# Linear attention as one unrolled pipeline over eight chunks, in a kernel of a four-layer transformer

## The chip, the cores and the metric

The kernel is one launch on one core of a Trainium2 chip. The metric is device time in microseconds (us); the time before is 7062.12 us, the median of three runs (7061.61 to 7062.69). A core has five engines that run side by side and meet at semaphores: TensorE (PE in the profile, PEld for its weight loads), VectorE (DVE), ScalarE (ACT), GpSimd (POOL) and SyncE (SP, which issues the transfers).

## The reference

Eight blocks run one after the other on a state of 4096 tokens by 128, kept in fast memory as `x_tok` (tokens on partitions) and, transposed, as `xT`. After each comes a layer norm. The change is in the third block, linear attention over four sequences of 1024 tokens, with 16 heads of 8:

```python
def _L1_attn_ref(x, Wq, Wk, Wv, Wo):
    Q = x @ Wq; K = x @ Wk; V = x @ Wv             # then split in heads
    Qf = elu(Qh) + 1.0
    Kf = elu(Kh) + 1.0
    Kv = jnp.einsum('bhlm,bhln->bhmn', Kf, Vh)     # one 8x8 state per head and sequence
    K1 = jnp.sum(Kf, axis=2)
    num = jnp.einsum('bhlm,bhmn->bhln', Qf, Kv)
    den = jnp.einsum('bhlm,bhm->bhl', Qf, K1) + EPS
    out = num / den[..., None]
    return out.transpose(0, 2, 1, 3).reshape(B, L, D) @ Wo
```

The block's output is added to its input. All is in float32.

## The kernel before

`transformer` calls the stages in order; each is a block of five instruction lists, one for each engine, with a barrier behind it. There is no scheduler: each engine runs its list in the written order, and an instruction that waits for a semaphore holds up all that stand behind it on its engine.

`linear_attention` is a loop over the four sequences (`Fori`, a real loop on each engine). In a sequence there are two parts.

The first takes the keys in four pairs of 128 tokens. GpSimd copies the pair of `xT` into `xs` (L836), TensorE projects it into keys and values in `p_kv` (`project`, L848), VectorE takes the minimum with zero (`low`, L905), ScalarE copies the values to `v` (L892) and takes the exponential of `low` (L893), VectorE makes the key features `kf` = max(k, 0) + exp(min(k, 0)) (L910), and TensorE adds kf'v up in `p_sum` (`gather`, L858). `p_kv`, `xs`, `low`, `kf` and `v` have two buffers. A column of ones in `v` gives the sum of the key features as well. Then VectorE keeps the blocks of `p_sum` that belong to one head: `kv` (L915) and `k1` (L916). These two are the sequence's state.

The second takes the queries in two chunks of 512 tokens: TensorE projects (L870), VectorE, ScalarE and VectorE make the features `qf` (L921, L896, L924), TensorE makes the numerators `p_num` (L874) and the denominators `p_den` (L875), VectorE adds 1e-6 (L927), inverts (L929) and multiplies (`mixed`, L932), TensorE projects with `wo` (L879), and VectorE adds the result to `x_tok` (L935). All of these tiles have one buffer, and on every engine the steps of a chunk stand in this order, one chunk behind the other, and the next sequence's keys behind both.

Of the kernel before, what the change touches and what calls it, by code (L numbers as in the profile page):

```python
# [10 lines left out]
ALU = mybir.AluOpType  # L11
ACT = mybir.ActivationFunctionType
AX = mybir.AxisListType

P = 128
# [775 lines left out]
def linear_attention(nc, g):  # L791
    with Phase(nc, "lin") as ph:
# [3 lines left out]
        same_head = ph.sb("same_head", [P, P])  # L796
        xs = ph.sb("xs", [P, 2, 2 * P])
# [14 lines left out]
        s_in, s_ones = ph.sem("in"), ph.sem("ones")  # L812
        s_xs, s_kvp, s_low, s_exp = ph.two("xs"), ph.two("kvp"), ph.two("low"), ph.two("exp")
        s_kf, s_v, s_used = ph.two("kf"), ph.two("v"), ph.two("used")
        s_tot, s_kv = ph.sem("tot"), ph.sem("kv")
        s_q, s_qlow, s_qexp, s_qf = ph.sem("q"), ph.sem("qlow"), ph.sem("qexp"), ph.sem("qf")
        s_nd, s_eps, s_rec, s_mix, s_y, s_res = (ph.sem(n) for n in ("nd", "eps", "rec", "mix", "y", "res"))
        PAIRS = TB // 2
        with nc.Block() as block:
# [9 lines left out]
            @block.gpsimd  # L829
            def _(pool):  # L830
                pool.memset(v[:], 1.0).then_inc(s_ones, 1)
                with pool.Fori(0, BATCH) as b:
                    for t in range(PAIRS):
                        s, n = t % 2, t // 2
                        pool.wait_ge(s_kvp[s], b * 2 + n)
                        pool.tensor_copy(xs[:, s, :], g.xT[:, bass.ds(b * SEQ + t * 2 * P, 2 * P)]).then_inc(s_xs[s], 1)  # L836

            @block.tensor
            def _(pe):
                pe.wait_ge(s_in, 80)  # L840
                with pe.Fori(0, BATCH) as b:
                    def project(t):
                        s, n = t % 2, t // 2
                        pe.wait_ge(s_xs[s], b * 2 + (n + 1))
                        pe.wait_ge(s_kf[s], b * 2 + n)
                        pe.wait_ge(s_v[s], b * 2 + n)
                        for i in range(2):
# [2335 lines left out]
```

## Time and profile before

| what | value |
|---|---|
| median of three runs | 7062.12 us |
| profiled execution | 7060.65 us, of which its span is 7058.9 us |
| busy in the span: TensorE, VectorE, ScalarE, GpSimd | 85%, 70%, 49%, 43% |
| mean granted clock of TensorE | 0.935 |
| linear attention: its first transfer is issued, its last result ends | 1478.38, 1628.13 us |

Times in the profile count from the span's start. The granted clock is the share of 2.4 GHz that TensorE was given: 0.50 is 1.2 GHz. A float32 matmul is two passes in the trace, so the counts of TensorE's rows are twice those in the code. The duration of a group of matmuls is to the end of its last, and the next group can start a little before that.

### The profile page before, as it was taken

What the parts mean: (1) busy time and instruction counts of PE and PEld (TensorE: products, weight loads), DVE (VectorE), ACT (ScalarE), POOL (GpSimd) and SP (SyncE); (2) the same over time, 40 slices, a digit from 0 to 9 for tenths busy, and PEclk for the clock granted to TensorE, in tenths of its full rate; (3) what the DMA queues carried; (4) which work ended last, traced back from release to release, by engine and by line L of the source; (5) the groups of instructions that cost most, each with busy time, mean ns of one, the idle gap of its engine ahead of it and who ended that gap; (6) DMA issues with size and microseconds to landing.
All of it is one profiled execution on the core that took longest, in us unless ns stands there. A gap on an engine that the chain in (4) does not pass through costs nothing. (4 is left out here: it accounts for less than half of the span.)

```text
span 7058.9 us, 223926 instructions
## 1 busy us (share of the span) xinstructions
PE 5993.4 (85%) x85514; PEld 3980.4 (56%) x85514; DVE 4926.6 (70%) x8518; ACT 3470.1 (49%) x5724; POOL 3052.2 (43%) x1935
## 2 busy tenths in 40 slices
PE   7999999762998987759988997899799879978995
PEld 4666666531675665536654664566466546655663
DVE  4888888347113664568967995898589769967985
ACT  4888888321333553235544553555355445534552
POOL 0000000000001000258856883888388568847882
PEclk8999999775999997879999999999999999999998
DMA  4000000000000000023322332233233223322332
GB/s 144 19 17 18 19 19 19 16 2 3 21 0 9 3 3 2 5 61 73 74 70 62 74 74 60 70 74 71 62 72 74 72 60 74 74 65 67 74 72 58
DMA packets 383744, 335.75 MB, mean 48 GB/s; under 512 B 176103, under 2 KB 270602, under 8 KB 382218
## 3 DMA queue, kind: packets, MB, share of 16 engines
q1 hardware_dynamic: 383370, 330.53, 18.6%
q8 instruction: 264, 4.33, 0.3%
q14 instruction: 110, 0.90, 0.0%
HBM read 79.39 MB, written 50.34 MB: 18 GB/s over the span
## 5 line engine op out<-in xcount | busy, mean ns | idle before, releaser
L2715 POOL TENSOR_TENSOR loc_rnorm<-loc_floor,minus_half 128x16 f32<-128x16 f32 x384 | 1118.2, 2912 | 278.7 <-DVE loc_floor L2529 257.1
L2389 PE MATMUL loc_p_w<-layer_wqkv,loc_sT 128*128 128x512 f32 x2304 | 1178.7, 621 | 14.2 <-DVE loc_part L2516 13.6
L2707 POOL TENSOR_TENSOR loc_rot<-loc_rot,loc_part 128x512 f32<-128x512 f32 x768 | 970.1, 1283 | 120.2 <-DVE loc_part L2516 120.2
L2514 DVE TENSOR_TENSOR loc_rot<-loc_p_w,layer_table 128x512 f32<-128x512 f32 x768 | 527.8, 687 | 331.8 <-ACT loc_square L2618 287.3
L496 DVE CUSTOM_DVE_ANT_0 att_biased<-att_p_s,time_bias 128x1024 f32<-128x1024 f32 x512 | 625.7, 1222 | 176.0 <-PE att_p_s L428 99.3
L2618 ACT ACTIVATE loc_square<-loc_p_w 128x512 f32<-128x512 f32 x768 | 436.6, 593 | 491.9 <-PE loc_p_w L2389 491.1
L546 ACT ACTIVATE att_probs<-att_biased,att_least 128x1024 f32<-128x1024 f32 x512 | 590.5, 1153 | 177.7 <-DVE att_least L496 168.5
L437 PE MATMUL att_p_t<-ident,att_probs 128*128 128x128 f32 x4096 | 564.8, 275 | 26.6 <-DVE att_pT L504 14.8
L437 PEld LDWEIGHTS att_p_t<-ident,att_probs 128*128 128x128 f32 x4096 | 469.0, 141 | 168.5 <-issue 59.5
L2389 PEld LDWEIGHTS loc_p_w<-layer_wqkv,loc_sT 128*128 128x128 f32 x2304 | 367.6, 193 | 277.8 <-ACT loc_v L2626 121.5
L2516 DVE TENSOR_TENSOR loc_part<-loc_p_w,layer_table 128x512 f32<-128x512 f32 x768 | 523.1, 681 | 0.0
L2722 POOL TENSOR_TENSOR loc_qn<-loc_rot,loc_rnorm 128x1024 f32<-128x1024 f32 x192 | 488.9, 2546 | 35.0 <-POOL loc_rnorm L2715 31.2
L583 POOL COPY att_v<-v_all 128x64 f32 (+1 forms) x64 | 15.2, 238 | 1124.7 <-PE att_p_o L449 1124.7
L2523 DVE TENSOR_REDUCE loc_power<-loc_square 128x8 f32<-128x512 f32 x768 | 477.6, 664 | 0.0
L2626 ACT ACTIVATE loc_v<-loc_p_w 128x512 f32<-128x512 f32 x384 | 229.6, 598 | 466.8 <-PE loc_p_w L2389 466.8
L2456 PEld LDWEIGHTS loc_p_x<-layer_wo,loc_oT 128*128 128x128 f32 x3072 | 367.7, 196 | 150.7 <-ACT loc_oT L2606 146.2
L2606 ACT ACTIVATE loc_oT<-loc_p_x 128x512 f32<-128x512 f32 x384 | 209.7, 594 | 465.6 <-PE loc_p_x L2395 465.6
L2456 PE MATMUL loc_p_x<-layer_wo,loc_oT 128*128 128x128 f32 x3072 | 402.9, 286 | 9.5 <-ACT loc_oT L2606 9.5
L2442 PE MATMUL loc_p_o<-loc_vw,loc_pT 64*32 64x64 f32 x24576 | 340.7, 225 | 47.6 <-issue 42.5
L504 DVE COPY att_pT<-att_p_t 128x512 f32<-128x512 f32 x512 | 351.0, 686 | 2.7 <-PE att_p_t L437 2.7
L2442 PEld LDWEIGHTS loc_p_o<-loc_vw,loc_pT 64*32 64x32 f32 x24576 | 288.6, 105 | 101.1 <-issue 83.6
L428 PE MATMUL att_p_s<-att_k,att_q 72*128 (+1 forms) x1024 | 323.2, 397 | 13.4 <-DMA att_k<-k_terms 12.9
(412 smaller groups left out, 11918.9 us busy)
## 6 DMA issues: line engine op xcount, KB each, us to landing
loc_vw<-loc_v SPq DMA_DIRECT2D x3060, 64.0 KB, 2.0
layer_rows<-mirror SPq DMA_DIRECT2D x388, 32.0 KB, 1.7
mirror<-x_tok SPq DMA_DIRECT2D x192, 64.0 KB, 1.6
layer_chunk<-mirror SPq DMA_DIRECT2D x96, 128.0 KB, 2.4
mirror<-x_tok SPq DMA_DIRECT2D x48, 256.0 KB, 2.3
layer_wqkv<-in_L_ffn_Wqkv SPq DMA_DIRECT2D x7, 1536.0 KB, 8.0
q_terms<-prj_parts SPq DMA_DIRECT2D x24, 384.0 KB, 3.2
att_q<-q_terms SPq DMA_DIRECT2D x64, 144.0 KB
```

The source lines that it names most:

```text
L437: mm = pe.transpose(p_t[n][:, j * P:(j + 1) * P], probs[:, t % 2, kt * P:(kt + 1) * P], g.ident[:])
L496: dve.tensor_tensor_reduce(biased[:, t % 2, :], p_s[t % 2][:], g.time_bias[:, TB - 1 - t:TB - 1 - t + SEQ], 1.0, -NEG, ALU.add, ALU.min, l ...
L546: act.activation(probs[:, t % 2, :], biased[:, t % 2, :], ACT.Exp, bias=least[:, t % 2:t % 2 + 1], scale=-1.0)\
L2389: pe.matmul(p_w[n % 2][:], sT[:, s, :], wqkv[:, m * CH:(m + 1) * CH], start=True, stop=True).then_inc(s_w, 1)
L2442: mm = pe.matmul(p_o[h][w * WINDOW:(w + 1) * WINDOW, pair * LOCAL_DH:(pair + 1) * LOCAL_DH], pT[rows, pair, w * WINDOW:(w + 1) * WINDOW], ...
L2456: mm = pe.matmul(p_x[0][:, 0:D], oT[:, pair, :], wo[:, pair, :], start=(pair == 0), stop=(pair == PAIRS - 1))
L2514: dve.tensor_tensor(rot[:, m], x, cos.to_broadcast([P, HH, LOCAL_DH]), ALU.mult)
L2516: dve.tensor_tensor(part[:, m].rearrange("p h (a d) -> p h a d", a=2), swapped, sin.rearrange("p b (a d) -> p b a d", a=2).to_broadcast([P ...
L2523: dve.tensor_reduce(power[:, m * HH:(m + 1) * HH], square[:, m], AX.X, ALU.add).then_inc(s_red, 1)
L2707: pool.tensor_tensor(rot[:, m], rot[:, m], part[:, m], ALU.add).then_inc(s_add, 1)
L2715: pool.tensor_tensor(rnorm[:, half], floor_[:, half], g.minus_half[:, 0:LOCAL_HEADS], ALU.pow).then_inc(s_pow, 1)
L2722: pool.tensor_tensor(qn[:], rot[:, 0:2].rearrange("p a h d -> p (a h) d"), across(rnorm[:, 0:LOCAL_HEADS], LOCAL_DH), ALU.mult).then_inc(s ...
```

## The change

The loop over sequences is gone on every engine. The stage is written out as one list over 16 pairs of keys and eight chunks of queries (`PAIRS` is now 16, `PER` = 4 pairs a sequence, `AHEAD` = 6 pairs ahead of the first multiply).

- `kv`, `k1`, `qf`, `den`, `mixed` and `p_y` have two buffers each. `p_q`, `p_num` and `p_den` have one, as before. The semaphores that there were for each buffer are one each now.
- The addition of 1e-6 is moved from VectorE to ScalarE (`denominators`, `Identity` with a bias tile `eps`), which reads `p_den` and writes `den`. The reciprocal writes to a tile of its own, `over`.
- TensorE makes the denominators ahead of the numerators, and those of chunk c + 1 ahead of the output projection of chunk c.
- Behind chunk c's multiply and ahead of its result VectorE has the minima and features of two pairs of keys of later sequences, those of chunk c + 2's queries, and, where a sequence's fourth pair is among them, its state.

The core of the diff:

```diff
+    PAIRS = NT // 2
+    PER = TB // 2
+    AHEAD = 6
...
+        eps = ph.sb("eps", [P, 1])
...
-        kv = ph.sb("kv", [P, D])
-        k1 = ph.sb("k1", [P, D])
+        kv = ph.sb("kv", [P, 2, D])
+        k1 = ph.sb("k1", [P, 2, D])
...
-        qf = ph.sb("qf", [P, CH])
-        den = ph.sb("den", [P, CH])
-        mixed = ph.sb("mixed", [P, CH])
+        qf = ph.sb("qf", [P, 2, CH])
+        den = ph.sb("den", [P, 2, CH])
+        over = ph.sb("over", [P, CH])
+        mixed = ph.sb("mixed", [P, 2, CH])
...
-        p_q, p_num, p_den, p_y = (ph.ps(n, [P, CH]) for n in ("q", "num", "den", "y"))
+        p_q, p_num, p_den = (ph.ps(n, [P, CH]) for n in ("q", "num", "den"))
+        p_y = [ph.ps(f"y{i}", [P, CH]) for i in range(2)]
...
-                with pool.Fori(0, BATCH) as b:
-                    for t in range(PAIRS):
-                        s, n = t % 2, t // 2
-                        pool.wait_ge(s_kvp[s], b * 2 + n)
-                        pool.tensor_copy(xs[:, s, :], g.xT[:, bass.ds(b * SEQ + t * 2 * P, 2 * P)]).then_inc(s_xs[s], 1)
+                pool.memset(eps[:], 1e-6).then_inc(s_eps, 1)
+                for pair in range(PAIRS):
+                    if pair > 1:
+                        pool.wait_ge(s_kvp, pair - 1)
+                    pool.tensor_copy(xs[:, pair % 2, :], g.xT[:, pair * 2 * P:(pair + 1) * 2 * P]).then_inc(s_xs, 1)
...
+                def project(pair):
+                    s = pair % 2
+                    pe.wait_ge(s_xs, pair + 1)
+                    if pair > 1:
+                        pe.wait_ge(s_kf, pair - 1)
+                        pe.wait_ge(s_v, pair - 1)
+                    for i in range(2):
+                        mm = pe.matmul(p_kv[s][:, i, :], xs[:, s, i * P:(i + 1) * P], wkv[:], start=True, stop=True)
+                    mm.then_inc(s_kvp, 1)
+
+                def gather(pair):
+                    s, b, t = pair % 2, pair // PER, pair % PER
+                    pe.wait_ge(s_kf, pair + 1)
+                    pe.wait_ge(s_v, pair + 1)
+                    if t == 0 and b > 0:
+                        pe.wait_ge(s_kv, b * 2)
+                    for i in range(2):
+                        mm = pe.matmul(p_sum[:], kf[:, s, i, :], v[:, s, i, :],
+                                       start=(t == 0 and i == 0), stop=(t == PER - 1 and i == 1))
+                    mm.then_inc(s_used, 1)
+
+                def queries(c):
+                    if c > 0:
+                        pe.wait_ge(s_qf, c)
+                    pe.matmul(p_q[:], wq[:], g.xT[:, c * CH:(c + 1) * CH], start=True, stop=True).then_inc(s_q, 1)
+
+                def mix(c):
+                    b = c // 2
+                    pe.wait_ge(s_qf, c + 1)
+                    pe.wait_ge(s_kv, b * 2 + 2)
+                    if c > 0:
+                        pe.wait_ge(s_den, c)
+                        pe.wait_ge(s_mix, c)
+                    pe.matmul(p_den[:], k1[:, b % 2, :], qf[:, c % 2, :], start=True, stop=True)
+                    pe.matmul(p_num[:], kv[:, b % 2, :], qf[:, c % 2, :], start=True, stop=True).then_inc(s_nd, 1)
+
+                def output(c):
+                    pe.wait_ge(s_mix, c + 1)
+                    if c > 1:
+                        pe.wait_ge(s_res, c - 1)
+                    for i in range(4):
+                        mm = pe.matmul(p_y[c % 2][:, i * D:(i + 1) * D], mixed[:, c % 2, i * P:(i + 1) * P], wo[:],
+                                       start=True, stop=True)
...
+                project(0)
+                project(1)
+                queries(0)
+                for pair in range(AHEAD):
+                    gather(pair)
+                    project(pair + 2)
+                    if pair == 1:
+                        queries(1)
+                    if pair == 3:
+                        queries(2)
+                        mix(0)
+                for c in range(NCH):
+                    if c + 1 < NCH:
+                        mix(c + 1)
+                    output(c)
+                    for pair in (2 * c + AHEAD, 2 * c + AHEAD + 1):
+                        if pair < PAIRS:
+                            gather(pair)
+                        if pair + 2 < PAIRS:
+                            project(pair + 2)
+                    if c + 3 < NCH:
+                        queries(c + 3)
...
+                def denominators(c):
+                    act.wait_ge(s_nd, c + 1)
+                    if c > 1:
+                        act.wait_ge(s_rec, c - 1)
+                    act.activation(den[:, c % 2, :], p_den[:], ACT.Identity, bias=eps[:]).then_inc(s_den, 1)
+
+                act.wait_ge(s_ones, 1)
+                act.wait_ge(s_eps, 1)
+                for pair in range(AHEAD):
+                    values(pair)
+                    if pair in (1, 3):
+                        query_exps(pair // 2)
+                denominators(0)
+                for c in range(NCH):
+                    for pair in (2 * c + AHEAD, 2 * c + AHEAD + 1):
+                        if pair < PAIRS:
+                            values(pair)
+                    if c + 2 < NCH:
+                        query_exps(c + 2)
+                    if c + 1 < NCH:
+                        denominators(c + 1)
...
-                        dve.tensor_scalar(den[:], p_den[:], 1e-6, None, ALU.add).then_inc(s_eps, 1)
-                        dve.wait_ge(s_eps, c + 1)
-                        dve.reciprocal(den[:], den[:]).then_inc(s_rec, 1)
-                        dve.wait_ge(s_rec, c + 1)
-                        dve.wait_ge(s_y, c)
-                        dve.tensor_tensor(mixed[:], p_num[:], den[:], ALU.mult).then_inc(s_mix, 1)
...
+                def state(b):
+                    dve.wait_ge(s_used, b * PER + PER)
+                    if b > 1:
+                        dve.wait_ge(s_nd, (b - 1) * 2)
+                    dve.tensor_tensor(kv[:, b % 2, :], p_sum[:, 0:D], same_head[:], ALU.mult).then_inc(s_kv, 1)
+                    dve.tensor_scalar(k1[:, b % 2, :], same_head[:], p_sum[:, D:D + 1], None, ALU.mult).then_inc(s_kv, 1)
...
+                def mixing(c):
+                    dve.wait_ge(s_den, c + 1)
+                    if c > 0:
+                        dve.wait_ge(s_mix, c)
+                    dve.reciprocal(over[:], den[:, c % 2, :]).then_inc(s_rec, 1)
+                    dve.wait_ge(s_rec, c + 1)
+                    if c > 1:
+                        dve.wait_ge(s_y, c - 1)
+                    dve.tensor_tensor(mixed[:, c % 2, :], p_num[:], over[:], ALU.mult).then_inc(s_mix, 1)
+
+                def result(c):
+                    dve.wait_ge(s_y, c + 1)
+                    x = g.x_tok[:, c * 4:(c + 1) * 4, :]
+                    dve.tensor_tensor(x, p_y[c % 2][:].rearrange("p (i d) -> p i d", i=4), x, ALU.add).then_inc(s_res, 1)
+
+                dve.wait_ge(s_in, 80)
+                for c in range(AHEAD // 2):
+                    lows(2 * c)
+                    lows(2 * c + 1)
+                    if c < 2:
+                        query_lows(c)
+                    features(2 * c)
+                    features(2 * c + 1)
+                    if c < 2:
+                        query_features(c)
+                    if c == 1:
+                        state(0)
+                for c in range(NCH):
+                    mixing(c)
+                    pairs = [pair for pair in (2 * c + AHEAD, 2 * c + AHEAD + 1) if pair < PAIRS]
+                    for pair in pairs:
+                        lows(pair)
+                    if c + 2 < NCH:
+                        query_lows(c + 2)
+                    for pair in pairs:
+                        features(pair)
+                    if c + 2 < NCH:
+                        query_features(c + 2)
+                    if pairs and pairs[-1] % PER == PER - 1:
+                        state(pairs[-1] // PER)
+                    result(c)
```

TensorE's list before: the end of a sequence's keys and its first chunk, up to the output projection. `lin_p_kv` is a pair's keys and values, `lin_p_sum` the state's sum, `lin_p_q`, `lin_p_num`, `lin_p_den` and `lin_p_y` queries, numerators, denominators and the output.

```order
L848 MATMUL lin_p_kv<-lin_wkv,lin_xs 128x256 x2
L858 MATMUL lin_p_sum<-lin_v,lin_kf 128x129 x4
L870 ISA
L870 MATMUL lin_p_q<-xT,lin_wq 128x512
L874 MATMUL lin_p_num<-lin_qf,lin_kv 128x512
L875 MATMUL lin_p_den<-lin_qf,lin_k 128x512
L879 MATMUL lin_p_y<-lin_wo,lin_mixed 128x128 x4
```

TensorE's list now, the piece of one chunk (c = 1) from the query projection ahead of it on.

```order
L867 MATMUL lin_p_q<-xT,lin_wq 128x512
L876 MATMUL lin_p_den<-lin_qf,lin_k 128x512
L877 MATMUL lin_p_num<-lin_qf,lin_kv 128x512
L884 MATMUL lin_p_y<-lin_wo,lin_mixed 128x128 x4
L860 MATMUL lin_p_sum<-lin_v,lin_kf 128x129 x2
L850 MATMUL lin_p_kv<-lin_wkv,lin_xs 128x256 x2
L860 MATMUL lin_p_sum<-lin_v,lin_kf 128x129 x2
L850 MATMUL lin_p_kv<-lin_wkv,lin_xs 128x256 x2
```

Two gathers and two projections of keys now stand behind each output projection, and denominators and numerators of the next chunk ahead of it.

VectorE's list before, from a sequence's state to the first chunk's result, with what each instruction waits for.

```order
L915 TENSOR_TENSOR lin_kv<-lin_p_sum,lin_same_head 128x128 [waits lin_nd,lin_used1,lin_used0]
L916 TENSOR_SCALAR lin_k<-lin_same_head,lin_p_sum 128x128
L921 TENSOR_SCALAR lin_qlow<-lin_p_q 128x512 [waits lin_qexp,lin_q]
L924 SCALAR_TENSOR_TENSOR lin_qf<-lin_p_q,lin_qexp 128x512 [waits lin_nd,lin_qexp]
L927 TENSOR_SCALAR lin_den<-lin_p_den 128x512 [waits lin_nd]
L929 RECIPROCAL lin_den<-lin_den 128x512 [waits lin_eps]
L932 TENSOR_TENSOR lin_mixed<-lin_p_num,lin_den 128x512 [waits lin_y,lin_rec]
L935 ISA [waits lin_y]
L935 TENSOR_TENSOR x_tok<-lin_p_y,x_tok 128x512
```

VectorE's list now, chunk 0.

```order
L990 RECIPROCAL lin_over<-lin_den 128x512 [waits lin_den]
L994 TENSOR_TENSOR lin_mixed<-lin_p_num,lin_over 128x512 [waits lin_rec]
L955 TENSOR_SCALAR lin_low<-lin_p_kv 128x256 [waits lin_exp,lin_kvp] x2
L977 TENSOR_SCALAR lin_qlow<-lin_p_q 128x512 [waits lin_qexp,lin_q]
L963 SCALAR_TENSOR_TENSOR lin_kf<-lin_p_kv,lin_expd 128x256 [waits lin_used,lin_v,lin_exp] x2
L983 SCALAR_TENSOR_TENSOR lin_qf<-lin_p_q,lin_qexp 128x512 [waits lin_nd,lin_qexp]
L970 TENSOR_TENSOR lin_kv<-lin_p_sum,lin_same_head 128x128 [waits lin_used]
L971 TENSOR_SCALAR lin_k<-lin_same_head,lin_p_sum 128x128
L999 TENSOR_TENSOR x_tok<-lin_p_y,x_tok 128x512 [waits lin_y]
```

Eight instructions stand between the multiply (L994) and the result (L999), the last two of them, the state, only in chunks 0, 2 and 4; the addition is gone from the list.

## Rows read from the trace of the kernel before

**Rows 1.** Stretches of the stage: each engine's busy us, then PEclk, DMA share, GB/s.

```profile
1478.00:1628.00 150.00, 82.65 (x240) 47.31 (x240) 69.26 (x88) 21.30 (x45) 6.90 (x17) 0.71 0.01 2
...
1496.00:1500.00 4.00, 0.93 (x3) 0.10 (x1) 3.00 (x2) 0.00 (x0) 0.00 (x0) 1.00 0.00 0
1500.00:1504.00 4.00, 2.17 (x9) 2.17 (x10) 1.74 (x2) 0.00 (x0) 0.00 (x0) 0.55 0.00 0
...
1524.00:1528.00 4.00, 2.92 (x13) 1.47 (x12) 1.73 (x6) 0.99 (x4) 0.40 (x1) 1.00 0.00 0
```

**Rows 2.** Groups by line, 1470 to 1630 us: busy, mean ns, idle before.

```profile
L929 DVE RECIPROCAL lin_den<-lin_den 128x512 f32<-128x512 f32 x8 | 26.8, 3353 | 0.3
...
L905 DVE TENSOR_SCALAR lin_low<-lin_p_kv 128x256 f32<-128x256 f32 x16 | 6.7, 421 | 13.3 <-PE lin_p_kv L848 13.2
...
L927 DVE TENSOR_SCALAR lin_den<-lin_p_den 128x512 f32<-128x512 f32 x8 | 5.5, 692 | 26.0 <-PE lin_p_den L875 26.0
...
L896 ACT ACTIVATE lin_qexp<-lin_qlow 128x512 f32<-128x512 f32 x8 | 5.0, 629 | 64.2 <-DVE lin_qlow L921 64.2
```

**Rows 3.** Timeline, first chunk: start, duration, instruction, idle before it.

```profile
1491.20 0.71 PE L858 MATMUL lin_p_sum<-lin_v,lin_kf 128*128 128x129 f32 x4 [0.80 <-DVE lin_kf L910]
...
1492.01 0.29 DVE L915 TENSOR_TENSOR lin_kv<-lin_p_sum,lin_same_head 128x128 f32<-128x128 f32 x1 [0.86 <-PE lin_p_sum L858]
1492.22 0.28 DVE L916 TENSOR_SCALAR lin_k<-lin_same_head,lin_p_sum 128x128 f32<-128x128 f32 x1
...
1494.95 1.12 PE L874 MATMUL lin_p_num<-lin_qf,lin_kv 128*128 128x512 f32 x2 [2.17 <-DVE lin_qf L924]
...
1495.91 1.02 PE L875 MATMUL lin_p_den<-lin_qf,lin_k 128*128 128x512 f32 x2
...
1501.08 0.69 DVE L932 TENSOR_TENSOR lin_mixed<-lin_p_num,lin_den 128x512 f32<-128x512 f32 x1
...
1501.83 2.08 PE L879 MATMUL lin_p_y<-lin_wo,lin_mixed 128*128 128x128 f32 x8 [4.90 <-DVE lin_mixed L932]
...
1504.07 0.69 DVE L935 TENSOR_TENSOR x_tok<-lin_p_y,x_tok 128x512 f32 x1 [2.30 <-PE lin_p_y L879]
```

**Rows 4.** Timeline, the stage's last result.

```profile
1627.44 0.69 DVE L935 TENSOR_TENSOR x_tok<-lin_p_y,x_tok 128x512 f32 x1 [2.29 <-PE lin_p_y L879]
```

**Rows 5.** Timeline, ScalarE: the table load, and a later stage's operation with bias.

```profile
1478.99 1.28 ACT L892 ACT_TABLE_LOAD   x1 [0.87 <-POOL lin_v L831]
...
3738.50 0.69 ACT L2921 ACTIVATE gff_gate<-gff_p_g,layer_b 128x512 f32<-128x512 f32 x1 [2.76 <-PE gff_p_g L2954]
```

**Rows 6.** Timeline, TensorE groups at the higher clock.

```profile
1443.83 1.16 PE L776 MATMUL bin_p_out<-bin_w2T,bin_hidden 128*128 128x128 f32 x8
...
1488.39 1.03 PE L848 MATMUL lin_p_kv<-lin_wkv,lin_xs 128*128 128x256 f32 x4
```

**Rows 7.** Timeline, TensorE groups at the lower clock.

```profile
1482.39 3.75 PE L848 MATMUL lin_p_kv<-lin_wkv,lin_xs 128*128 128x256 f32 x8 [5.66 <-DMA lin_same_head<-in_c_same_head]
...
1486.14 1.00 PE L858 MATMUL lin_p_sum<-lin_v,lin_kf 128*128 128x129 f32 x4
...
1579.80 2.08 PE L874 MATMUL lin_p_num<-lin_qf,lin_kv 128*128 128x512 f32 x2 [2.17 <-DVE lin_qf L924]
1581.67 1.92 PE L875 MATMUL lin_p_den<-lin_qf,lin_k 128*128 128x512 f32 x2
```

**Rows 8.** Waits: engine, line, releaser: us in total, times, longest.

```profile
PE lin_p_y L879 <- DVE lin_mixed L932: 39.2, 8, 4.9
...
PE loc_p_o L2442 <- issue: 42.5, 24, 2.3
PE loc_p_s L2421 <- issue: 37.0, 42, 1.6
...
PE mla_p_x L1397 <- issue: 3.4, 1, 3.4
```

**Rows 9.** Timeline, TensorE at the turn of the loop: the second sequence's first keys.

```profile
1517.93 3.36 PE L848 MATMUL lin_p_kv<-lin_wkv,lin_xs 128*128 128x256 f32 x8
```

More of the change, by code:

```diff
@@ new lines, in output @@
+                def output(c):
[5 more added lines that the diff above has]
+                                       start=True, stop=True)
+                    mm.then_inc(s_y, 1)
+                pe.wait_ge(s_in, 80)
+                project(0)
+                project(1)
@@ L883, in _, with values @@
             @block.scalar
             def _(act):
-                with act.Fori(0, BATCH) as b:
-                    for t in range(PAIRS):
-                        s, n = t % 2, t // 2
-                        act.wait_ge(s_low[s], b * 2 + (n + 1))
-                        if t == 0:
-                            act.wait_ge(s_ones, 1)
-                        act.wait_ge(s_used[s], b * 2 + n)
-                        act.activation(v[:, s, :, 0:D], p_kv[s][:, :, D:2 * D], ACT.Copy).then_inc(s_v[s], 1)
-                        act.activation(expd[:, s], low[:, s], ACT.Exp).then_inc(s_exp[s], 1)
-                    for n in range(2):
-                        act.wait_ge(s_qlow, b * 2 + (n + 1))
-                        act.activation(qexp[:], qlow[:], ACT.Exp).then_inc(s_qexp, 1)
+                def values(pair):
+                    s = pair % 2
+                    act.wait_ge(s_low, pair + 1)
+                    if pair > 1:
+                        act.wait_ge(s_used, pair - 1)
+                    act.activation(v[:, s, :, 0:D], p_kv[s][:, :, D:2 * D], ACT.Copy).then_inc(s_v, 1)
+                    act.activation(expd[:, s], low[:, s], ACT.Exp).then_inc(s_exp, 1)
@@ new lines, in lows, with features @@
+                def lows(pair):
+                    s = pair % 2
+                    dve.wait_ge(s_kvp, pair + 1)
+                    if pair > 1:
+                        dve.wait_ge(s_exp, pair - 1)
+                    dve.tensor_scalar(low[:, s], p_kv[s][:, :, 0:D], 0.0, None, ALU.min).then_inc(s_low, 1)
+                def features(pair):
+                    s = pair % 2
+                    dve.wait_ge(s_exp, pair + 1)
+                    dve.wait_ge(s_v, pair + 1)
+                    if pair > 1:
+                        dve.wait_ge(s_used, pair - 1)
+                    dve.scalar_tensor_tensor(out=kf[:, s], in0=p_kv[s][:, :, 0:D], scalar=0.0, in1=expd[:, s],
+                                             op0=ALU.max, op1=ALU.add).then_inc(s_kf, 1)
@@ new lines, in query_features @@
+                def query_features(c):
+                    dve.wait_ge(s_qexp, c + 1)
+                    if c > 1:
+                        dve.wait_ge(s_nd, c - 1)
+                    dve.scalar_tensor_tensor(out=qf[:, c % 2, :], in0=p_q[:], scalar=0.0, in1=qexp[:],
+                                             op0=ALU.max, op1=ALU.add).then_inc(s_qf, 1)
+                def mixing(c):
+                    dve.wait_ge(s_den, c + 1)
+                    if c > 0:
+                        dve.wait_ge(s_mix, c)
+                    dve.reciprocal(over[:], den[:, c % 2, :]).then_inc(s_rec, 1)
+                    dve.wait_ge(s_rec, c + 1)
+                    if c > 1:
+                        dve.wait_ge(s_y, c - 1)
+                    dve.tensor_tensor(mixed[:, c % 2, :], p_num[:], over[:], ALU.mult).then_inc(s_mix, 1)
```

84 lines of the change are left out of this document (10 added, 74 removed).

## The prediction

> **What bounds the stage now.** Only the linear attention stage is touched, so I began with the table of stretches [rows 1]. The stage lies in the 150 us from 1478 to 1628 of a span of 7058.9 us. VectorE is busy for 69.26 us of them and TensorE for 82.65 us, at a mean granted clock of 0.71; that is, it is often at the lower of its levels, 1.2 GHz, and not at 2.4 GHz. No engine fills the stage, so a chain of waits does. The groups by line [rows 2] name it: eight reciprocals take 26.8 us, and before the addition ahead of each (L927) VectorE sits idle for 26.0 us in total, for lin_p_den from TensorE. The timeline then shows the chain link by link [rows 3]. Once the query features are there, TensorE makes numerator and denominator (1494.95 to 1496.93), VectorE adds, inverts and multiplies until 1501.77, TensorE projects from 1501.83, and VectorE adds the result at 1504.07. TensorE has nothing to do from 1496.93 to 1501.83. The multiply of the first chunk begins at 1501.08 and the last result ends at 1627.44 + 0.69 = 1628.13 [rows 3, 4]: 127.05 us for what follows the first reciprocal.
>
> **What goes.** Eight additions of 0.69 us (5.5 us, rows 2) leave VectorE. In each is now one ScalarE instruction with a bias from memory. ScalarE's row of that size with such a bias is 0.69 us, and the group without one 0.63 us [rows 2, 5]; I take 0.69. It runs while VectorE works on keys, after the denominator matmul, so outside the fill it costs nothing. It would cost if ScalarE came to it late: in a chunk it has two copies, three exponentials and this, below 3.5 us in a cycle of over 8.
> The other thing to go is the order: keys, queries and features of later chunks stand between a chunk's multiply and its result, where VectorE used to wait for the projection; and TensorE's key matmuls stand behind the projection, beside the next reciprocal.
>
> **What a chunk costs now.** I count from one multiply's start to the next's. Take TensorE at 2.4 GHz first.
> - Multiply 0.69, then TensorE starts at 0.75 (1501.08 to 1501.83, rows 3) with denominator and numerator of the next chunk: 1.92 until the next group can start, 1.98 until they end (1494.95 to 1496.93, rows 3).
> - Output projection, eight passes: 1.16 at this clock (the nearest row, the stage before's group of eight of the same shape [rows 6]), 2.08 at the lower one [rows 3]; and 0.16 from there to VectorE's addition (2.24 less 2.08, rows 3). So the result can start at 0.75 + 1.92 + 1.16 + 0.16 = 3.99.
> - Meanwhile VectorE does two minima and two feature operations of 0.42 and two query operations of 0.69 [rows 2, 3]: 0.69 + 1.68 + 1.38 and some 0.3 of gaps and of waiting for ScalarE's exponentials make 4.0. Both come at the same moment.
> - Result 0.69 and a gap of 0.04, reciprocal with its gap 3.38 (3.35, rows 2). Cycle: 3.99 + 0.73 + 3.38 = **8.1 us**.
> Every second chunk (0, 2 and 4) VectorE also forms the next sequence's state, ahead of the result in its queue. This wait is new. It is for two gathers that stand on TensorE behind the output projection, with one key projection between them. Gather 0.58 and projection 0.98 in a row (0.71 and 1.03 on their own, rows 3, 6): the second gather starts at 3.83 + 0.58 + 0.98 = 5.39, the state 0.81 after it (1491.20 to 1492.01) and it is done 0.50 later (1492.22 + 0.28) at 6.7. Queued behind are the result and the next reciprocal, so the cycle is 6.7 + 0.73 + 3.38 = **10.8 us**. In chunk 4 no key projection is left: 9.9.
> At the end of such a cycle TensorE has been idle since 3.83 + 2 x (0.58 + 0.98) + 0.98 = 7.9 (the last for a query projection, two passes of 512 like the 1.02 of lin_p_den, rows 3), and gets work at 10.8 + 0.75: 3.6 us. Before, TensorE waited 4.9 us ahead of the output projection, eight times [rows 8], and this ended in the lower clock: 1.00 in 1496 to 1500, 0.55 in the next 4 us, which hold the projection [rows 1]. So I take the cycles after 0, 2 and 4, and after them 6 and 7, where TensorE has only some 4 us of work, as starting at 1.2 GHz. There numerator and denominator take 2.08 + 1.92 less their overlap = 3.79 [rows 7], 3.75 until the next can start, and the projection 1.16 to 2.08, by when the clock comes back; with the middle, 1.6, the result is at 0.75 + 3.75 + 1.6 + 0.16 = 6.3 and the cycle **10.4**. In the ordinary cycles TensorE is idle only for about 1 us before the next multiply; there I let it keep 2.4 GHz, as it does in 1524 to 1528, busy for 2.92 of 4 us [rows 1].
>
> **The fill.** The first multiply comes later, since six pairs of keys and three query projections now stand ahead of it or beside it. TensorE from 1482.39: two projections of keys at the lower clock 3.75 [rows 7], a query projection 1.2, a wait of 1.2 for the features (they wait behind the query's minimum on VectorE); two gathers, two projections and a query 4.0; a wait of 1.3 for the next features; the same 4.0 again; numerator and denominator 2.0. That is 1499.9; ScalarE 0.7, reciprocal 3.4: first multiply at 1504.0 against 1501.08, 2.9 later. The one table load of 1.28 us (four before) now stands behind the first copy instead of ahead of it [rows 5]; it ends near 1486.6 and the exponential near 1487.0, while VectorE still waits for the query projection at 1487.3, so it costs nothing; uncovered it would be 1.28.
>
> **Sum.** From the first multiply: 10.8 + 10.4 + 10.8 + 10.4 + 9.9 + 10.4 + 10.4, and for the last chunk 0.75 + 2.24 + 0.69 = 3.7: 76.8 us, in place of 127.05. Less the fill's 2.9, the gain is 127.05 - 76.8 - 2.9 = 47.3 us. The profiled execution took 7060.65 us (1.75 around its span), so 7013.3; it is 1.5 below the median of 7062.12, against which I forecast 7062.1 - 47.3 = **7015 us**. The rest of the program I cost at nothing: every stage starts behind a barrier.
>
> **Bounds.** VectorE's own work after the change is 8 x (3.35 + 4 x 0.69) + 32 x 0.42 + 4 x 0.57 = 64.6 us, so it is never the bound; a gain over 80 us is excluded. Of TensorE's clock I know neither end for this order: with 2.4 GHz throughout and 1.2 GHz throughout the gain is 57 and 21 us (below).
>
> **Rivals.**
> - *The clock holds.* TensorE stays at 2.4 GHz through the stage. Cycles 10.8, 8.1, 10.8, 8.1, 9.9, 8.1, 8.1, and 2.8: 66.7, gain 57.5, 7005 us. For it: the denser work. Against it: 3.6 us of idleness after three states, and the light tail. 0.12.
> - *The clock never rises.* Then TensorE is the bound: 3.79 + 2.08 + 2 x 1.00 + 3.75 + 1.92 = 13.5 us a cycle [rows 3, 7], 15.1 with a state (13.2 in chunk 4), 10.8 in chunks 5 and 6; 95.7 in all. In the fill the groups after the first two take some 10 us more, of which the waits of 2.5 give back: first multiply at 1511, end at 1606.7, gain 21, 7041 us. Against it: that a TensorE that works without pause came to 2.4 GHz each time, as in 1524 to 1528. 0.10. The Trainium skill, page "TensorE: Matmul & The Clock Gate", section "A second HAM failure mode: psum-queue depth-cycling", says that small idle gaps between groups of matmuls can make the clock swing between its two levels. By that rule the ordinary cycles would fall too, and the time would go toward this rival's. The trace speaks half against it: 1524 to 1528 has such gaps and 1.00.
> - *Code fetch inside the stage.* The loops are unrolled, TensorE's list is about four times as long. In another stage that is written out at length (multilevel attention, mla in the names) TensorE once waited 3.4 us for nothing that the profile shows [rows 8]. Two of these in the chain: gain 40, 7022 us. 0.06.
> - *Slower, by code that is moved.* The list grows by about 40 rows on TensorE and 35 on ScalarE and VectorE, and everything behind it lies elsewhere in the instruction memory, the long loops of the last stage too. There TensorE waits without a visible cause 24 times (42.5 us) and 42 times (37.0 us) [rows 8]. If these are loop turns that miss their code and the shift doubles them, 79.5 us are added, 7062.1 - 47.3 + 79.5 = 7094 us; it is slower from 47.3 us on, some 40 more such waits. 0.04; 0.02 more for a half of it, which eats the gain (within 0.2%), and 0.03 for the mirror case in which they shrink (below 7000). The Trainium skill, "Runtime: NRT & Kernel Launch", section "Instruction fetch mechanics", says that going straight on over a block boundary is mostly hidden and that a taken branch out of the window held stalls. By it the rival before this one costs nothing and the old loops should have paid. The trace shows no such payment at the turn of this loop, where TensorE goes from the output projection into the next keys with no idle time ahead of them [rows 9].
> - *The pipeline does not overlap*, for a wait that I have read wrongly: 0.01.
>
> **How the numbers follow.** My forecast has 0.62. Range: from the clock that holds, with 4 us below it, to near the clock that never rises: 7001 to 7037. The likeliest case alone is 7009 to 7024: which cycles start at the lower clock is worth 2.3 us each, and the fill is good to 3. Differences below 0.2% (14 us) can't be told from no change. Faster holds all cases but three: 0.62 + 0.12 + 0.10 + 0.06 + 0.03 = 0.93; same 0.02 + 0.01 = 0.03; slower 0.04.
>
> **What would show it.** Right: a stage of about 100 us; reciprocals 8 to 11 us apart, the long distances where lin_kv stands between them; VectorE's idle time ahead of lin_kv about 2 us each in the last three; granted clock near 0.8; one table load; idle time ahead of the reciprocals next to nothing. Wrong: reciprocals 13 us apart (clock), or late stages that differ by more than a few us (code). My sum is wrong if the query features or ScalarE's denominators turn out to be what the reciprocal waits for, since I cost both at nothing.

## The result: a stage 52 us shorter, a program 12 us faster

| | before | changed |
|---|---|---|
| median of 20 runs | 7061.61 us (7048.74 to 7070.88) | 7049.70 us (7040.75 to 7061.59) |
| profiled execution, its span | 7060.65, 7058.9 us | 7046.30, 7044.5 us |
| mean granted clock of TensorE | 0.935 | 0.938 |

The ratio of the runs is 0.9986, with a 95% interval of 0.9979 to 0.9992. The changed kernel is faster, clear of the noise, but by 12 us, where 47 were forecast and 7001 to 7037 us was the range.

Part 1 of the two pages, before and changed, does not tell where the time went: VectorE has 6.7 us less work (eight additions are gone), TensorE 19.7 us less, the shares are the same.

```profile
PE 5993.4 (85%) x85514; PEld 3980.4 (56%) x85514; DVE 4926.6 (70%) x8518; ACT 3470.1 (49%) x5724; POOL 3052.2 (43%) x1935
```

```profile
span 7044.5 us, 223825 instructions
...
PE 5973.7 (85%) x85514; PEld 3974.3 (56%) x85514; DVE 4919.9 (70%) x8510; ACT 3473.2 (49%) x5729; POOL 3048.8 (43%) x1936
```

VectorE's part of the timeline of the changed kernel has the stage's first multiply, the last result, and the next stage's first instruction:

```profile
1502.56 0.69 DVE L994 TENSOR_TENSOR lin_mixed<-lin_p_num,lin_over 128x512 f32<-128x512 f32 x1
...
1575.55 0.69 DVE L999 TENSOR_TENSOR x_tok<-lin_p_y,x_tok 128x512 f32<-128x512 f32 x1 [2.17 <-PE lin_p_y L884]
1576.77 1.22 DVE L107 TENSOR_REDUCE I-3160_total<-x_tok 128x8 f32 x1 [0.53 <-PEq L822]
```

They answer to [rows 3, 4]. The stage ends at 1576.24 us, before it was 1628.13: 51.9 us earlier. So the stage did what was forecast of it, and some 38 us of it were given back behind it. To find where, I took, in both traces, the times between VectorE's first instruction in one stage and its first in the next. They agree within 1.6 us nearly everywhere. These do not (before, changed): linear attention 144.2 and 92.3; **multilevel attention 482.3 and 527.0**; hedgehog 198.2 and 193.3; the six local attentions of the last stage together 3294.8 and 3289.5, with single ones up to 5 us apart. So 44.8 us are lost in multilevel attention, two blocks behind the changed one, whose code was not touched. The first and last line of it in VectorE's timeline, before:

```profile
2260.22 4.28 DVE L1718 TENSOR_SCALAR mla_bqs<-mla_bqk 128x4 f32<-128x4 f32 x1 [7.72 <-DMA mla_wk<-in_L_attn_wk]
...
2742.50 1.22 DVE L107 TENSOR_REDUCE I-9185_total<-x_tok 128x8 f32 x1 [0.55 <-PEq L1309]
```

And of the changed kernel:

```profile
2208.19 4.19 DVE L1809 TENSOR_SCALAR mla_bqs<-mla_bqk 128x4 f32<-128x4 f32 x1 [7.81 <-DMA mla_wk<-in_L_attn_wk]
...
2735.22 1.22 DVE L107 TENSOR_REDUCE I-9533_total<-x_tok 128x8 f32 x1 [0.55 <-PEq L1400]
```

What TensorE waits for there, in the changed kernel (engine, line, releaser: us, times, longest):

```profile
PE mla_p_o L1539 <- issue: 22.8, 30, 2.2
PE mla_p_o L1541 <- issue: 17.9, 12, 2.0
...
PE mla_p_x L1488 <- issue: 6.9, 2, 3.6
```

Before, the same two lines (L1448 and L1450 there) had one row, with short waits:

```profile
PE mla_p_o L1448 <- issue: 5.1, 20, 0.7
```

"issue" is a wait for nothing that the profile shows. 22.8 + 17.9 - 5.1 = 35.6 us of the 44.8 are on these two lines, the product of probabilities and values (`mla_p_o`). TensorE's timeline of the changed kernel shows one such wait close up:

```profile
2393.64 0.32 PE L1539 MATMUL mla_p_o<-mla_pT,mla_vx 128*32 128x64 f32 x8 [0.25 <-issue]
2393.75 0.32 PE L1541 MATMUL mla_p_o<-mla_pT,mla_vw 128*32 128x64 f32 x8
...
2395.09 0.32 PE L1541 MATMUL mla_p_o<-mla_pT,mla_vw 128*32 128x64 f32 x8
2397.24 0.32 PE L1539 MATMUL mla_p_o<-mla_pT,mla_vx 128*32 128x64 f32 x8 [1.83 <-issue]
2397.38 0.29 PE L1541 MATMUL mla_p_o<-mla_pT,mla_vw 128*32 128x64 f32 x8
```

The product is a run of 128 passes that all have their data. A group of eight passes and their eight weight loads begins every 0.11 us, so 256 instructions go by in about 1.8 us. In the middle of it, with nothing to wait for, TensorE stops for 1.83 us. In the row of queues for this stretch alone (2394.0 to 2397.3 us) one packet of instructions arrives on the queue q8; its record has 16384 bytes, from 2394.56 to 2395.82:

```profile
q8 instruction: 1, 0.02, 2.4%
```

This led to the theory of the experiments: TensorE's code comes in blocks, and what decides is where in the code a block ends.

### The profile page after: what moved, and what is told of

Read it like the earlier page. It is cut to its first block and busy times, and to the rows that moved or that the text cites. A ratio compares the mean times of both kernels' runs of the same rounds, so it can differ in the third digit from the quotient of the medians.

```text
span 7044.5 us, 223825 instructions
## 1 busy us (share of the span) xinstructions
PE 5973.7 (85%) x85514; PEld 3974.3 (56%) x85514; DVE 4919.9 (70%) x8510; ACT 3473.2 (49%) x5729; POOL 3048.8 (43%) x1936
## 5 line engine op out<-in xcount | busy, mean ns | idle before, releaser
L2480 PE MATMUL loc_p_w<-layer_wqkv,loc_sT 128*128 128x512 f32 x2304 | 1176.3, 620 | 13.8 <-DVE loc_part L2607 13.4
```

The source lines that it names most:

```text
L2480: pe.matmul(p_w[n % 2][:], sT[:, s, :], wqkv[:, m * CH:(m + 1) * CH], start=True, stop=True).then_inc(s_w, 1)
```

## The experiments

**Where the loss is.** Counting a float32 matmul as two weight loads and two passes, and with the waits and the loop's own instructions, the change makes TensorE's code ahead of multilevel attention 392 instructions longer (256 + 136). The first four kernels move that code alone, and no other engine's, by small matmuls that no one reads:

```diff
 # linear_attention, TensorE; n = 30, 16 and 46 in the changed kernel
+                for _ in range(30):
+                    pe.matmul(p_y[1][:, 0:8], g.ones[0:1, :], g.ones[0:1, 0:8], start=True, stop=True)
                 pe.wait_ge(s_in, 80)
```

In the kernel before it is the same with n = 34 and `p_y`. What was expected of 30:

> The changed kernel with 30 small matmuls (one row by eight columns) ahead of TensorE's wait for the weights in the linear attention stage, so that all of TensorE's code behind it lies 120 instructions further on: with the 392 that the change added, by my count, 512 from where it lay before. Between the two traces the linear stage became 51.9 us shorter and the multilevel stage 44.8 us longer (VectorE's first in one stage to its first in the next). Theory fetch: TensorE's code is fetched in blocks, and in the multilevel stage a block's end now falls into a part that has no queued work to cover the fetch; then multilevel returns to 482 us (was 527), the linear stage stays at 92 us or loses up to 2, and the total is about 7002. Theory clock: the multilevel stage met another state of TensorE's clock or other weather; then it stays at 527 and the total at 7046 to 7050. Theory other lists: it is ScalarE's or VectorE's code that moved; then it stays at 527 too.

Measured: 7012.1 us (ratio to before on the same chip 0.9942, 0.9925 to 0.9959). Multilevel attention takes 482.2 us. TensorE's waits there are those of before again:

```profile
PE mla_p_o L1541 <- issue: 5.1, 20, 0.7
```

The padding itself cost 7 us at the stage's head: the layer norm ahead and the stage take 131.3 us together, 124.2 without it. Of 16:

> The same with 16 small matmuls, 64 instructions on, 56 short of the place before. Theory fetch: something between 482 and 527 us for the multilevel stage, or either of the two, as the block's end falls; the waits for nothing visible ahead of the two lines of the value mix say which. Clock or other lists: 527.

Measured: 501.5 us, one run at 6999.2 us. The waits for the two lines are between the others:

```profile
PE mla_p_o L1543 <- issue: 10.8, 7, 2.1
PE mla_p_o L1541 <- issue: 10.3, 23, 2.1
```

Of 46:

> The same with 46 small matmuls, 184 instructions on, 64 past the place before. Theory fetch: as for 16, from the other side. Clock or other lists: 527.

Measured: 486.5 us, 7012.5 us; 16 us of it are the padding's, by the layer norm ahead (47.9 for 31.9). Of the kernel before with 34:

> The kernel before with 34 small matmuls ahead of TensorE's wait for the weights in the linear stage: 136 instructions, which is the shift of 392 less 256. Theory fetch with a period of 256 instructions: the multilevel stage takes 527 us and the total is about 7062 + 45 + up to 5 for the small matmuls = 7110. With a period of 512 the effect may differ, 482 to 527. Clock or other lists: 482 us and about 7065.

Measured: 7080.8 us, against 7052.7 for the kernel before on the same chip; multilevel attention 528.2 us. The loss of the changed kernel was made in the kernel before, with no change but the place of TensorE's code. The total was 29 us under what I had expected. I had counted from 7062, and the kernel before takes 9 us less on this chip; and where I had added 45 and up to 5, the two traces differ by 46 in this stage, 10.6 in the layer norm ahead, 3.7 less in the linear stage, and 34 less in local attention (below). The shift was 136, in the changed kernel 392, and both cost the same; a shift of 512 costs as little as none: the period is 256.

**Without the padding's price.** From here the padding stands at the head of the layer norm behind the linear stage, ahead of TensorE's wait for the first normed tile:

```diff
 def layer_norm(nc, g, transposed=True, pad=0):
...
+                    for _ in range(pad):
+                        pe.matmul(turned[0][:, 0:8], g.ones[0:1, :], g.ones[0:1, 0:8], start=True, stop=True)
                     with pe.Fori(0, BATCH // 2) as it:
```

> The changed kernel with the same 120 instructions of padding on TensorE, but at the start of the layer norm behind the linear stage, where TensorE has been idle for 10.9 us. Theory fetch: the multilevel stage stays at 482 us as with the padding at the stage's head, the 7 us that the padding cost there are gone (VectorE's first in the layer norm before to its first in the one behind, 131.3 us with the padding, is 124.2 again), and the whole gain of the linear stage is in the total: 52 us below the kernel before on the same chip. Theory that it was the padding's work at the stage's head, or the shift of the linear stage's own code, that helped the multilevel stage: 527 us there.

Measured: 7004.9 us against 7050.3 for the kernel before (0.9933, 0.9917 to 0.9950), 45 us less, where 52 were expected. Multilevel attention 482.2 us, layer norm and linear stage 124.2. The padding is not quite free, the layer norm behind takes 43.3 us for 40.1: the sixty passes last 12.94 us, longer than TensorE's idle time of 10.91. The other 3 us stand in no single stage.

Two more places complete the curve:

> The changed kernel with 22 small matmuls in the layer norm behind the linear stage: 392 + 88 = 480 instructions from the place before, 32 short of two blocks of 256. Theory fetch with a period of 256: measured so far are 482 us at 0 and at 512, 486 at 576 (64 past), 528 and 527 at 136 and at 392, 502 at 456; so this lies on the falling side, 483 to 500 us. No period, or a count that only happens to fit: anything up to 527.

Measured: 494.2 us, total 6995.9.

> The same with 54: 392 + 216 = 608 instructions, 96 past two blocks. Theory fetch with a period of 256: on the rising side, between the 486 at 64 and the 527 at 136. The padding itself is longer than TensorE's idle time there and adds some 15 us to the layer norm.

Measured: 504.1 us, total 7027.0; the layer norm took 13.4 us more.

| shift of TensorE's code from the place before | 0, 512 | 576 | 608 | 136, 392 | 456 | 480 |
|---|---|---|---|---|---|---|
| the same within 256 | 0 | 64 | 96 | 136 | 200 | 224 |
| multilevel attention, us | 482.3, 482.2 | 486.5 | 504.1 | 528.2, 527.0 | 501.5 | 494.2 |

At the six places measured it is one curve with one hill, up from 0 to 136 and down from there. That the place of TensorE's code within 256 instructions decides over these 45 us is shown.

How it does so, the traces show in good part. The stage's first sequence is written out, the other three are a loop, with eight token tiles in its body. TensorE's list for one turn of that loop is 4184 instructions in the trace, 523 a tile: a little over two blocks of 256. The instructions arrive on q8 in packets of 16384 bytes, two or a little more a tile: 69 in the stage before, 72 in the changed kernel. In the loop of the changed kernel 23 of the 24 runs of `mla_p_o` hold a wait of over 0.5 us, 36.3 us together; the eight runs outside the loop hold none, and the whole stage before has one, of 0.73 us. Each of the 23 waits ends 1.2 to 1.6 us after a packet on q8 has come in. In the kernel before with its code moved by 136 there are 23 such waits again, of 34.7 us, and each ends 1.2 to 1.5 us after a packet. So they are waits for code. Argued and not shown is why they come at this place only: with little over two blocks a tile, a block's end falls at nearly the same point of each tile, and where this is inside the dense run there is no queued work to cover the fetch.

The Trainium skill, "Runtime: NRT & Kernel Launch", section "Instruction fetch mechanics", says that code comes in blocks of 256 instructions and that the cost of going over a block's boundary is mostly hidden. The first the experiments bear out, by the period of 256; the second holds in the kernel before and at a shift of 0, and is off by 45 us at 136.

**The stage itself.** Does the clock pay what the forecast made it pay, and the wait for the state? First, VectorE forms the state later:

```diff
                     dve.reciprocal(over[:], den[:, c % 2, :]).then_inc(s_rec, 1)
+                    if late is not None:
+                        state(late)          # the state that stood ahead of result(c - 1)
                     dve.wait_ge(s_rec, c + 1)
...
                     if pairs and pairs[-1] % PER == PER - 1:
-                        state(pairs[-1] // PER)
+                        late = pairs[-1] // PER
                     result(c)
```

> The same, and VectorE forms the state between the next chunk's reciprocal and its multiply, not ahead of the result. Theory state wait and clock: the wait for the gathers (3.5, 1.9 and 1.1 us in the trace after) is hidden by the reciprocal, TensorE's idle time falls from 3.5 to some 2 us, and it stays at 2.4 GHz in the chunks behind; the linear stage goes from 92.3 us to about 84. Rival, clock on its own: it falls all the same in the chunks 1 and 3, whose results then wait 2.8 us as now; the stage goes to 88. Rival, nothing: the projection binds, 92.

Measured: 6994.2 us (0.9921, 0.9905 to 0.9938); the stage takes 82.9 us. VectorE's timeline around the second multiply:

```profile
1508.82 3.34 DVE L992 RECIPROCAL lin_over<-lin_den 128x512 f32<-128x512 f32 x1
1512.08 0.23 DVE L972 TENSOR_TENSOR lin_kv<-lin_p_sum,lin_same_head 128x128 f32<-128x128 f32 x1
1512.23 0.28 DVE L973 TENSOR_SCALAR lin_k<-lin_same_head,lin_p_sum 128x128 f32<-128x128 f32 x1
1512.42 0.68 DVE L998 TENSOR_TENSOR lin_mixed<-lin_p_num,lin_over 128x512 f32<-128x512 f32 x1
...
1516.14 0.69 DVE L1003 TENSOR_TENSOR x_tok<-lin_p_y,x_tok 128x512 f32<-128x512 f32 x1 [0.16 <-PE lin_p_y L886]
```

The state waits for nothing any more, and the result behind it 0.16 us where it waited 2.77. For the second of these TensorE's rows give the reason. The denominators of chunk 2, in the changed kernel:

```profile
1514.81 2.05 PE L876 MATMUL lin_p_den<-lin_qf,lin_k 128*128 128x512 f32 x2 [3.54 <-DVE lin_mixed L994]
```

And with the late state:

```profile
1513.25 1.10 PE L878 MATMUL lin_p_den<-lin_qf,lin_k 128*128 128x512 f32 x2 [1.59 <-DVE lin_mixed L998]
```

After 1.59 us of idleness in place of 3.54 TensorE works at 2.4 GHz and not at 1.2. Counted from one multiply to the next, the cycles that formed a state (those that begin with the multiplies of chunks 0, 2 and 4) are 1.8, 1.9 and 1.1 us shorter, the cycles 1 and 3 behind them 2.6 each: about half of the gain is the wait for the state, half the clock. Cycle 5 gained nothing: TensorE is idle for 3.32 us at its start, since no keys are left to work on, and the result of chunk 5 waits 2.74 us as before.

Second, the same with matmuls for nothing where TensorE has no work in the last chunks:

```diff
                     if c + 3 < NCH:
                         queries(c + 3)
+                    for _ in range({4: 3, 5: 4, 6: 4}.get(c, 0)):
+                        pe.wait_ge(s_res, c)
+                        pe.matmul(p_y[(c + 1) % 2][:], wq[:], g.xT[:, 0:CH], start=True, stop=True)
```

> The same as the one with the late state, and TensorE has 3, 4 and 4 matmuls of 128x512 whose outputs are overwritten behind its work in chunks 4, 5 and 6, where it idled 4.4 to 4.9 us; the padding is less by as many instructions. Theory clock: denominators and numerators of the last three chunks take 1.9 instead of 3.7 us, the last projection 1.2 instead of 2.1, and the stage is 4 to 5 us shorter than with the late state alone. Rival, a clock that pays nothing there: no difference, or longer by what the extra matmuls hold up.

Measured: 6985.3 us (0.9910, 0.9894 to 0.9927); the stage takes 77.6 us, 5.3 less. The stage's stretch in the three kernels (each engine's busy us, then granted clock, DMA share, GB/s), changed:

```profile
1478.00:1577.00 99.00, 64.95 (x240) 42.77 (x240) 61.37 (x81) 21.86 (x50) 6.85 (x18) 0.79 0.01 4
```

Late state:

```profile
1478.00:1568.00 90.00, 61.42 (x246) 40.85 (x246) 61.58 (x81) 21.64 (x50) 6.89 (x18) 0.85 0.01 4
```

With the extra matmuls:

```profile
1478.00:1562.00 84.00, 64.62 (x263) 41.20 (x263) 60.66 (x80) 21.91 (x50) 6.88 (x18) 0.94 0.02 4
```

The clock rises from 0.71 before to 0.79, 0.85 and 0.94, while VectorE's work stays the same in the three. Third, the addition back on VectorE (ScalarE's `denominators` are gone):

```diff
+                    dve.wait_ge(s_nd, c + 1)
+                    dve.tensor_scalar(den[:, c % 2, :], p_den[:], 1e-6, None, ALU.add).then_inc(s_den, 1)
                     dve.wait_ge(s_den, c + 1)
```

> The changed kernel padded as in the first of these, with the addition of 1e-6 back on VectorE, ahead of the reciprocal. If the chain is result, reciprocal, multiply on VectorE as the trace after shows, the addition is in it eight times with 0.73 us, less ScalarE's 0.7 in the first chunk: the linear stage goes from 92.3 to 97.5 us. If VectorE has slack there, as it had in the kernel before ahead of the addition, it stays at 92 to 94.

Measured: the stage takes 100.4 us, 8.1 more (5.2 were expected), in one run of 7008.0 us. The addition is on the chain, 0.7 us in each chunk, and something comes on top: with longer chunks TensorE is idle longer. Ahead of chunk 3 it is 2.11 us for 1.37, its numerators then take 1.91 us for 1.02, and the third state, which waited 1.92 us in the changed kernel, waits 3.58:

```profile
1532.50 0.29 DVE L969 TENSOR_TENSOR lin_kv<-lin_p_sum,lin_same_head 128x128 f32<-128x128 f32 x1 [3.58 <-PE lin_p_sum L862]
```

**Is there such a curve in the last stage too?** The kernel with the extra matmuls, its padding split over two layer norms (10 and 9), and a second padding behind multilevel attention, again in two layer norms:

> The kernel with the late state and the matmuls that keep the clock, its padding of 19 split over the two layer norms ahead of the multilevel stage (10 and 9, so that neither takes longer than TensorE's idle time there), and 17 and 17 more in the two layer norms behind it: the multilevel stage's code lies where it did, all that is behind it 136 instructions further on. In six executions with the last stages' code at another place its six local attention parts took 3295, 3290, 3285, 3276, 3261 and 3261 us together. Theory that the place of the code decides there too: the two low ones were shifted by 136 and 456 from the place before, so 3261 and a total about 22 us below the kernel with the matmuls (6985): 6964. Theory that this was scatter from one execution to the next: 3283 and 6984, since single runs of one kernel spread over 14 us.

Measured: 6972.0 us (0.9896, 0.9880 to 0.9913), local attention 3272.5 us together, half way between the two expectations. The interval of the kernel with the extra matmuls, 0.9894 to 0.9927, overlaps this one.

> The same with 25 and 25 behind the multilevel stage, 200 instructions on. Theory of the place: 456 is 200 more than 256, so this is the place of the other low one; local attention 3261 us, total 6964, plus 1 or 2 for padding that is longer than the idle time. Scatter: 3283 and 6985.

Measured: **6957.4 us** against 7046.1 for the kernel before (0.9875, 0.9858 to 0.9891), local attention 3252.6 us. It is the fastest of all, 89 us below the kernel before. Its four runs lie at 6949 to 6960 us, those of the kernel with the extra matmuls at 6984 to 6991, and the kernel before differs by only 4 us between the two chips. So moving the last stages' code by 200 brings some 24 us.

That this goes by the place within 256, as in multilevel attention, is not shown. At 200 the two executions have 3261 and 3253 us of local attention, and the six at 0 (the kernel before and five padded ones) 3281 to 3295. But at 136 three kernels have 3290, 3273 and 3261, and at 64, 96 and 224 it is 3276, 3280 and 3272. There is one profiled execution at each point, they come from more than one chip, and the one with 3253 is the fastest of its kernel's four runs.

## Why the prediction was wrong

**The step that failed** is one sentence: "The rest of the program I cost at nothing: every stage starts behind a barrier." A barrier keeps waits from crossing a stage's end, not the place of the code. The term costed at nothing was +44.8 us in multilevel attention, less 4.9 in the hedgehog stage. Those 4.9 us stay open: two other kernels with that stage's code moved by 136 have 198.8 and 198.4 us there, and only this one 193.3. With both, and with the rest of the program 2.4 us shorter, the linear stage's 51.9 leave the 14.4 us between the two spans. The 12 us between the medians are less than the 0.2% below which the prediction saw no change, a case to which it gave 0.03.

**The rival came near and was put in the wrong place.** "Slower, by code that is moved" had the mechanism, 0.04 for slower and 0.02 for within 0.2%, but looked for it in the last stage's loops, because the largest waits without a cause stood there [rows 8]. They were stalls that the kernel already paid. What mattered was where it could pay and did not yet: a dense stretch of short passes in tiles of little more than two blocks. The row that I had for that stage, 3.4 us once [rows 8], is a part of another cost: over the whole stage there are two such waits (3.40 and 3.11 us), at the two turns of the loop over the sequences, and the changed kernel has them too (3.59 and 3.35). I had also concluded that with a stall at taken branches the old loops should have paid at their turns. That doesn't follow: TensorE's list in the old loop was some 140 instructions, little more than half a block, while the loop that does pay is 4184 long. My price for the rival, 79.5 us by doubling two rows of the last stage, was 1.8 times the 44.8 of another stage; that it came as near is luck.

**Code fetch inside the changed stage** shows nowhere: none of TensorE's waits there is for "issue", and with padding of 64, 120 and 184 instructions at its head the stage took 93.3, 91.1 and 93.2 us for 92.3.

```profile
PE lin_p_den L876 <- DVE lin_mixed L994: 21.3, 7, 4.9
PE lin_p_kv L850 <- DMA lin_same_head<-in_c_same_head: 5.3, 1, 5.3
PE lin_p_y L884 <- DVE lin_mixed L994: 4.8, 1, 4.8
PE lin_p_sum L860 <- DVE lin_kf L963: 2.2, 2, 1.1
```

**The stage's sum** held: 51.9 for 47.3. First multiply at 1502.56 (1504.0 forecast). From one multiply to the next 11.4, 10.3, 9.9, 10.3, 9.0, 9.4, 9.8 and 3.6 for the last, against 10.8, 10.4, 10.8, 10.4, 9.9, 10.4, 10.4 and 3.7. The pattern is the forecast one, with the lower clock in the denominators of cycles 1, 3, 5 and 6 (2.04 to 2.05 us) and in the last projection (2.08), and the higher in those of cycles 2 and 4 (1.10). The ordinary cycle, 8.1 us by my sum, is 7.7 in the kernel with the late state. Two sizes were off. The state came after a wait of 1.92 us where the clock was high and 3.47 in chunk 0, where I had assumed a high clock: the fill ends with 2.36 us of idleness and the clock was down (2.05 us for two denominator passes). And the minima follow each other by less than their length (two of them 0.75 us, where I had taken 0.84), so VectorE was done a little sooner. The clock that holds and the clock that never rises are both excluded by the row of the stage, 0.79.

**The addition**: I costed ScalarE's part at nothing and VectorE's at a gain hidden in the sum of a chunk. The first holds: VectorE waits for ScalarE's denominators once, in the fill. For the second the experiment gives a price larger than the addition's own length, 8.1 us for eight of 0.69.

**The clock and small gaps.** The ordinary cycles have a gap on TensorE of 1.2 to 1.6 us each. In the changed kernel it comes ahead of the chunks 3 and 5:

```profile
1525.13 1.10 PE L876 MATMUL lin_p_den<-lin_qf,lin_k 128*128 128x512 f32 x2 [1.37 <-DVE lin_mixed L994]
...
1545.31 1.10 PE L876 MATMUL lin_p_den<-lin_qf,lin_k 128*128 128x512 f32 x2 [1.22 <-DVE lin_mixed L994]
```

The granted clock of the stretch around the first of them, 1521 to 1533, is 1.00; around the gap of 3.54 us it is 0.61:

```profile
1521.00:1533.00 12.00, 9.10 (x43) 6.14 (x41) 9.89 (x13) 2.46 (x6) 1.60 (x4) 1.00 0.00 0
...
1512.00:1518.00 6.00, 3.19 (x4) 1.52 (x5) 5.34 (x8) 1.78 (x5) 0.00 (x0) 0.61 0.01 4
```

So what the prediction quoted from the Trainium skill ("TensorE: Matmul & The Clock Gate", section "A second HAM failure mode: psum-queue depth-cycling"), taken as a rule by which the ordinary cycles would have fallen as well, did not decide here. In this stage all gaps of 2.36 us and more were followed by the lower clock, and none of those of 1.1 to 1.4 us.

## What to carry to other kernels

Whoever adds or removes instructions on TensorE moves all code behind them. Compare the stages of the two traces one by one before judging an edit, and test with padding of some tens of instructions whether an untouched stage has changed: here an edit worth 52 us showed as 12. In a pipeline with one long operation on VectorE, put what waits for TensorE behind that operation and not ahead of it, and look at TensorE's idle time for the clock of what comes next: extra matmuls that no one reads paid for themselves in three chunks (5.3 us).

## What the runs showed of the hardware

- The place of TensorE's code within 256 instructions changed an untouched stage of 482 us by up to 46 us, on a curve with a single hill at the six places measured, and the same in two kernels (527.0 and 528.2).
- A wait of this kind is 0.7 to 2.2 us long (23 in the changed kernel), stands inside a run of passes that wait for no one, and ends 1.2 to 1.6 us after a packet of 16384 bytes has come in on q8.
- At the two turns of a loop of 4184 instructions on TensorE it waited 3.0 to 3.7 us each, in all fourteen traces, whatever the place of the code.
- Sixty passes of one row by eight columns, thirty matmuls, took 12.94 us, 0.22 us a pass: padding isn't free unless it stands in idle time. The row is from TensorE's timeline of the kernel with 30 in the layer norm:

```profile
1576.47 12.94 PE L155 MATMUL I-3160_p_turned<-ones 1*128 1x8 f32 x60 [1.05 <-PEq L824]
```

Left open: why a block's end costs a wait at one point of the dense run and none at another, what made the hedgehog stage 4.9 us shorter, and what makes local attention vary by 20 to 40 us between places of the code.
